# Third layer norm of a decoder layer: centred tokens go on without their inverse roots, which enter later

## The edit

The two tiles are centred (mean subtracted) as soon as their statistics are there, and turned, copied and used for the gate and all up projections in that form. The inverse root is computed behind the centring. It enters as the scale (negated) in the exponential of the gate's logits, now one activation for each tile; in the routing weights, for which ScalarE scales the scores into `score_r`; as its square in the shared expert's sum (relu squared is of degree two); and in the residual, where ScalarE scales `x` in place. The add of shared sum and residual becomes one `scalar_tensor_tensor` for each tile instead of one `tensor_tensor` for both. The unread matmuls ahead of the turning are 4 instead of 7. Expert inputs are `m_xt` times the weight as before; the weight now holds the root.

```diff
-WARM_NORM = 7
+WARM_NORM = 4
...
         for t in range(QT):
-            pe.wait_ge(norm_done, 2 * QT + t + 1)
+            pe.wait_ge(centred, t + 1)
             for c in range(KC):
                 mm = pe.transpose(ps[:, XT_BANKS[t], c * P:(c + 1) * P], x[:, t, c * P:(c + 1) * P], ident[:])
...
         act.wait_ge(gate_mm, 1)
-        act.activation(score_1[:].rearrange("p t e -> p (t e)"), ps[:, G_BANK, 0:QT * NE], ACT.Exp, scale=-1.0).then_inc(gexp_done, 1)
+        act.wait_ge(roots_ready, 1)
+        for t in range(QT):
+            act.activation(score_1[:, t, :], ps[:, G_BANK, t * NE:(t + 1) * NE], ACT.Exp, scale=root_neg[:, t:t + 1]).then_inc(gexp_done, 1)
+
+        act.wait_ge(score_done, 1)
+        for t in range(QT):
+            act.activation(score_r[:, t, :], score[:, t, :], ACT.Copy, scale=x_rstd[:, 2, t:t + 1]).then_inc(scaled, 1)
+        for t in range(QT):
+            act.activation(x[:, t], x[:, t], ACT.Copy, scale=x_rstd[:, 2, t:t + 1]).then_inc(whole, 1)
...
-        variances(2)
-        normalise(2, [ps[:, Y_BANK, t * D:(t + 1) * D] for t in range(QT)], x)
+        for t in range(QT):
+            dve.wait_ge(x_st, QT * 2 + t + 1)
+            dve.bn_aggr(x_moments[:, 2, t, :], x_stats[:, 2, t, :]).then_inc(var_done, 1)
+        for t in range(QT):
+            dve.wait_ge(var_done, QT * 2 + t + 1)
+            dve.tensor_scalar(x[:, t, :], ps[:, Y_BANK, t * D:(t + 1) * D], x_moments[:, 2, t, 0:1], None, ALU.subtract).then_inc(centred, 1)
+        link(dve.tensor_scalar(x_var[:, 2], x_moments[:, 2, :, 1], EPS, None, ALU.add))
+        dve.wait_ge(root_done, 3)
+        inverse_roots(dve, link, x_var[:, 2], x_rstd[:, 2], x_work, link)
+        dve.tensor_scalar(root_neg[:], x_rstd[:, 2], -1.0, None, ALU.mult).then_inc(roots_ready, 1)
+        dve.tensor_tensor(root_sq[:], x_rstd[:, 2], x_rstd[:, 2], ALU.mult).then_inc(roots_ready, 1)
...
-        dve.wait_ge(gexp_done, 1)
+        dve.wait_ge(gexp_done, QT)
         link(dve.tensor_scalar(score_1[:], score_1[:], 1.0, None, ALU.add))
-        link(dve.reciprocal(score[:], score_1[:]))
+        dve.reciprocal(score[:], score_1[:]).then_inc(score_done, 1)
+        dve.wait_ge(score_done, 1)
         link(dve.tensor_tensor(score_b[:], score[:], pair(e_bias), ALU.add))
...
-        dve.tensor_tensor(weight[:], score[:], chosen[:, 0], ALU.mult).then_inc(weight_done, 1)
+        dve.wait_ge(scaled, QT)
+        dve.tensor_tensor(weight[:], score_r[:], chosen[:, 0], ALU.mult).then_inc(weight_done, 1)
...
         dve.wait_ge(down_mm, 1)
-        dve.tensor_tensor(result[:], ps[:, DOWN_BANKS[0], :].rearrange("p (t d) -> p t d", t=QT), x[:], ALU.add).then_inc(add_done, 1)
+        dve.wait_ge(roots_ready, 2)
+        for t in range(QT):
+            dve.wait_ge(whole, t + 1)
+            add = dve.scalar_tensor_tensor(result[:, t], ps[:, DOWN_BANKS[0], t * D:(t + 1) * D], root_sq[:, t:t + 1], x[:, t], ALU.mult, ALU.add)
+        add.then_inc(add_done, 1)
```

More of the change, by code:

```diff
@@ L199, in decoder_layer @@
     x_work = m.sb("x_work", [P, 5, QT])
+    root_neg, root_sq = (m.sb(n, [P, QT]) for n in ("root_neg", "root_sq"))
     pick = m.sb("pick", [H, H, HP])
@@ L229, in decoder_layer @@
          "gate_and_bias": ([P, (KC + 1) * NE], F32), "numbers": ([P, NE], F32), "score": ([P, QT, NE], F32),
-         "score_1": ([P, QT, NE], F32), "score_b": ([P, QT, NE], F32), "best": ([P, QT, 8], F32), "best_at": ([P, QT, 8], U32),
+         "score_1": ([P, QT, NE], F32), "score_r": ([P, QT, NE], F32), "score_b": ([P, QT, NE], F32), "best": ([P, QT, 8], F32), "best_at": ([P, QT, 8], U32),
          "chosen": ([P, TOPK, QT, NE], F32), "weight": ([P, QT, NE], F32), "weight_rows": ([NE, NQ], F32), "weight_all": ([P, NE - BY_PE, NQ], F32),
@@ L234, in decoder_layer @@
     (stage_0, w_self, x_t, k_hl, q_hl, bv, k_h0, k_l0, val_0, m_xt, routed_t, relu, hidden, s_relu, s_hidden, part, result, normed, select,
-     shared_w, gate_and_bias, numbers, score, score_1, score_b, best, best_at, chosen, weight,
+     shared_w, gate_and_bias, numbers, score, score_1, score_r, score_b, best, best_at, chosen, weight,
      weight_rows, weight_all, ident_b) = (places[n] for n in (
          "stage_0", "w_self", "xT", "k_hl", "q_hl", "bv", "k_h0", "k_l0", "val_0", "moe_xT", "routed_t", "relu", "hidden", "s_relu", "s_hidden",
-         "part", "result", "normed", "select", "shared_w", "gate_and_bias", "numbers", "score", "score_1",
+         "part", "result", "normed", "select", "shared_w", "gate_and_bias", "numbers", "score", "score_1", "score_r",
          "score_b", "best", "best_at", "chosen", "weight", "weight_rows", "weight_all", "ident_b"))
@@ L297, in decoder_layer @@
         "up_mm relu_done hid_done down_mm part_done add_done stored")
+    centred, roots_ready, scaled, score_done, whole = m.sems("centred roots_ready scaled score_done whole")
     acc_mm, rows_out, *all_in = m.sems("acc_mm rows_out all_in0 all_in1")
@@ L493, in _ @@
         for t in range(QT):
-            sp.wait_ge(norm_done, 3 * QT + t + 1)
+            sp.wait_ge(norm_done, 2 * QT + t + 1)
             sp.dma_start(out[t * P:(t + 1) * P], normed[:, t, :]).then_inc(stored, 16)
```

## What the kernel has to compute

```python
def _layernorm(x, axis=-1, eps=1e-05):
    m = jnp.mean(x, axis=axis, keepdims=True)
    v = jnp.var(x, axis=axis, keepdims=True)
    return (x - m) / jnp.sqrt(v + eps)

x = _layernorm(x + cross_attention(x, ctx_1024, ...))
x = _layernorm(x + moe_forward(x, gate_w, expert_bias, w_up, w_down, shared_w_up, shared_w_down))

def moe_forward(x, ...):                      # 8 experts, the best 2 for each token, hidden width 352
    scores = jax.nn.sigmoid(xf @ gate_w.T)
    _, sel = jax.lax.top_k(scores + expert_bias, 2)
    routed_in = xf[token] * score_of_its_expert      # scaled ahead of the expert
    h = jnp.square(jax.nn.relu(routed_in @ w_up[e].T))          # bf16
    routed_out = h @ w_down[e].T
    hs = jnp.square(jax.nn.relu(xf @ shared_w_up.T))            # f32
    return sum_of_routed_out + hs @ shared_w_down.T
```

## Where the time went without the edit

| | |
|---|---|
| median of 3 runs (lowest to highest) | 245.75 us (244.43 to 258.37) |
| the profiled execution | 244.57 us |
| its span on the slowest core, core 0 | 242.8 us |
| spans of the other cores | 237.9 to 242.6 us |
| granted clock of the cores | 0.981 to 0.989 |
| busy on core 0: TensorE matmul, VectorE, ScalarE | 221.1 us (91%), 157.8 us (65%), 125.9 us (52%) |
| chain of work that ended last: TensorE, VectorE, ScalarE | 67%, 8%, 5% |

### One profiled run, no edit

The page is one execution under the profiler, slowest core; times in us unless marked ns, Lnnn a source line. Parts: engine busy times, 40 slices in busy tenths (PEclk is TensorE's granted clock), DMA queues, the critical chain, the costliest instruction groups (busy, mean ns, idle before and its releaser), DMA issues.

```text
span 242.8 us, 6289 instructions; the slowest of 8 cores (237.9 to 242.8 us)
## 1 busy us (share of the span) xinstructions
PE 221.1 (91%) x2508; PEld 169.9 (70%) x2510; DVE 157.8 (65%) x306; ACT 125.9 (52%) x248; POOL 77.7 (32%) x93
## 2 busy tenths in 40 slices
PE   6599995999997899999889999999999999999980
PEld 6368784988886668877677777677776775877760
DVE  3181952677778986623739947969887487546754
ACT  2124655898897975641436356545446441014871
POOL 6045235432473450451126726133880000000000
PEclk9979999799999999999999999999999999999997
DMA  5899978887989770400000000050599600003001
GB/s 135 218 370 160 200 167 255 246 191 224 266 197 342 216 238 12 159 16 0 0 3 3 3 3 3 3 175 16 134 152 172 140 3 3 0 1 111 0 0 43
DMA packets 17350, 27.78 MB, mean 114 GB/s; under 512 B 1733, under 2 KB 12746, under 8 KB 17066
## 3 DMA queue, kind: packets, MB, share of 16 engines
q1 hardware_dynamic: 15402, 23.72, 34.4%
q0 software_dynamic: 1488, 2.88, 7.6%
q10 hardware_dynamic: 432, 0.79, 1.2%
HBM read 22.14 MB, written 6.56 MB: 118 GB/s over the span
## 4 chain that ended last, share of the span: by engine, by line
PE 67%; DMA 12%; DVE 8%; ACT 5%; issue 4%; SPq 2%; DVEq 0%; ACTq 0%
PE ps L899 12%; PE ps L880 11%; DMA scratch_r<-r_sb 7%; PE ps L683 5%; PE ps L741 4%; PE ps L706 4%; DMA xT<-in_xT 4%; PE ps L928 3%; PE ps L844 3%; PE ps L912 3%; PE ps L653 3%; PE ps L624 2%; PE ps L982 2%; PE ps L755 2%; PE ps L998 2%
## 5 line engine op out<-in xcount | busy, mean ns | idle before, releaser
L1233 ACT ACTIVATE probs<-ps 128x1024 f32<-128x1024 f32 x32 | 31.0, 1022 | 25.0 <-PE ps L880 25.0
L1480 DVE TENSOR_SCALAR probs<-probs 128x1024 f32<-128x1024 f32 x32 | 25.2, 797 | 15.9 <-ACT probs L1233 15.9
L538 POOL TENSOR_TENSOR key<-rot_a,rot_b 128x256 f32<-128x256 f32 x16 | 14.3, 891 | 55.6 <-DVE rot_b L1350 55.4
L899 PE MATMUL ps<-probs,val 128*32 128x256 f32 x512 | 30.9, 382 | 0.5 <-DVE probs L1480 0.5
L553 POOL TENSOR_TENSOR k_l<-key,k_h 128x512 fp32r<-128x512 f32 x16 | 21.9, 1370 | 18.9 <-ACT k_h L1115 18.9
L1367 DVE CUSTOM_DVE_ANT_0 sc<-ps,bias 128x512 f32<-128x512 f32 x32 | 21.5, 682 | 7.8 <-DMA bias<-scratch_r 5.2
L880 PE MATMUL ps<-q,k_h 32*128 32x256 f32 x512 | 25.1, 290 | 0.8 <-ACT q L1200 0.7
L1138 ACT ACTIVATE probs<-sc,neg_max 128x512 f32<-128x512 f32 x32 | 23.3, 728 | 3.7 <-PE ps L741 2.6
L880 PEld LDWEIGHTS ps<-q,k_h 32*128 32x128 f32 x512 | 19.0, 185 | 6.5 <-issue 5.3
L899 PEld LDWEIGHTS ps<-probs,val 128*32 128x32 f32 x512 | 15.0, 109 | 11.2 <-DVE probs L1480 0.9
L741 PE MATMUL ps<-ident,probs 128*128 128x128 f32 x128 | 19.6, 276 | 3.0 <-DVE probs_t L1375 2.5
(11 more groups left out here) (182 smaller groups left out, 466.4 us busy)
## 6 DMA issues: line engine op xcount, KB each, us to landing
scratch_r<-r_sb SPq DMA_DIRECT2D x12, 384.0 KB, 4.3
bias<-scratch_r SPq DMA_DIRECT2D x8, 384.0 KB, 4.5
bias<-scratch_r SPq DMA_DIRECT2D x8, 256.0 KB, 4.0
kst<-k_hl SPq DMA_DIRECT2D x12, 128.0 KB, 5.8
moe_up<-in_upT POOLq DMA_DIRECT2D x4, 352.0 KB, 9.3
ctx_in<-in_ctx SPq DMA_DIRECT2D x4, 256.0 KB, 10.7
stage<-in_xWkv SPq DMA_DIRECT2D x2, 512.0 KB, 9.1
trig<-in_trig SPq DMA_DIRECT2D x4, 256.0 KB, 5.9
```

The costliest lines, as they stand in the source:

```text
L899: mm = pe.matmul(ps[h * XR:(h + 1) * XR, XO_BANK, part * NQ:(part + 1) * NQ], val[:, 2 * j + kk_, o:o + XR], probs_2[:, (2 * d + h // 2) % ...
L1233: act.activation(probs_2[:, b % PROBS], ps[:, 2 * a:2 * a + 2, :], ACT.Exp, scale=XD ** -0.5).then_inc(exp2_done, 1)
L1480: dve.tensor_scalar(probs_2[:, b % PROBS], probs_2[:, b % PROBS], CLIP_HI, CLIP_LO, ALU.min, ALU.max).then_inc(clip_done, 1)
```

## Forecast, written ahead of the run

A serial path (statistics, root, tokens, turning, gate, weights) was taken to bound the kernel at about 209 to 217 us. Gain 1.2 - 0.05 - 0.05, about 1.1 us, from 245.1 gave 244.0 us, between 243.0 and 245.3.

## On the chip

The edit saved 0.78% of the run time.

Over 21 executions of each kernel, side by side, the ratio of the new time to the old is 0.9922, with a 95% interval of 0.9894 to 0.9951. Of 245 us that is 1.9 us less (1.2 to 2.6). The medians over all 21 are 244.8 us after and 247.43 us before; both hold executions in which the cores of one die ran at a lower clock, and the ratio leaves those out. The profiled execution took 243.1 us, against 244.57 us.

The account below looks back on a forecast made before the run.

Parts of the forecast that it names:

- The mechanism: Ahead of turning: root and refinements leave the serial path, about 1.25 us; unread matmuls cut from 14 pieces to 8.
- The turning starts 1.2 us earlier: Turning of the tokens starts at about 210.75 us instead of 211.97; gate and turned copies move with it.
- The roots are ready before the logits: On VectorE behind the centring: roots done at about 212.1 us, logits at about 212.8, so no wait.
- The second exponential fills the slack of 0.19 us, 0.05 us lost: Behind the gate: one more activation of about 0.18 us about fills TensorE's slack at the weights; 0.05 us lost.
- The longer add, 0.05 us charged: Add of 0.69 us becomes two of perhaps 0.45, delaying the next square 0.2 us, taken to be spare.
- The sum of 1.1 us: Net gain over the kernel: 1.2 - 0.05 - 0.05, about 1.1 us; the rest, bound by TensorE, moves forward unchanged.
- The time of 244.0 us: Whole kernel: forecast from 245.1 us, the middle of the two lower of three runs; range 243.0 to 245.3.
- The way to a slower kernel: TensorE idles before the first centred tile or at the weights, clock drops: about 248 us; slower by over 2%: 0.02.

## Afterwards

### Why the prediction was right or wrong

The main cause of the measured gain: the inverse root (ScalarE's logarithm and exponential, three refinements and their semaphores) has left the path from the cross-attention's sum to the experts, and three unread matmuls that hid it have left with it. "The stretch", from the start of the norm statistics behind the cross-attention to the start of the last layer norm's output, fell from 30.66 to 29.36 us on all 8 cores. Each part alone gives nothing: with 7 unread matmuls kept, the changed kernel's stretch was 30.64 us; with only the unread matmuls cut to 4, it stayed at 30.66 us on six cores and rose to 32.3 us on two.

- *The mechanism*, root and refinements off the path, matmuls cut so that TensorE is free as the first centred tile comes: right.
- *The turning starts 1.2 us earlier*: this is the step that failed, by its size. Measured 1.36 us, and 1.41 us at the gate. That the unread matmuls set the moment was right: with one fewer the turning started only 0.11 us sooner, and the stretch was 0.05 us shorter. But the prediction held TensorE for 1.87 us from the first of their 8 pieces (208.88 to 210.75), and they held it for 1.73 us (208.71 to 210.44); that is the 0.14 us. The other 0.05 us came in the turning: before, the first weight load had waited 0.31 us for the tokens and began together with the first matmul, and the copy of the turned tokens began 0.47 us behind that; now the load begins 0.11 us ahead of the matmul, and the copy 0.42 us behind it.
- *The roots are ready before the logits*: right, at 211.54 us against 212.41.
- *The second exponential fills the slack of 0.19 us, 0.05 us lost*: too small. It was taken to add 0.18 us; the two take 0.42 us for 0.18, so 0.24. Each takes 0.26 us with its scale read from a tile, where one for both tiles with a fixed scale took 0.18. Of the slack only 0.14 us could be used, since TensorE starts 0.05 us behind the weights even when it waits for them. Its gain of 1.41 falls to 1.30 at the turning of the weights: 0.11 us lost.
- *The longer add, 0.05 us charged*: it took 0.88 us for 0.69, and nothing of it reached the end. TensorE's gain stays at 1.29 us behind it and at the end. It used up the room there: the down projection behind it is now released by VectorE's square.
- *The sum of 1.1 us*: 1.30 us measured in the stretch. In it the gain up to the gate was 0.21 us too low, the loss at the exponential 0.06 us too low, and the 0.05 us for the add was not lost. Of the whole time 1.1 us would be a ratio of 0.9955, just outside 0.9894 to 0.9951; 1.30 us is 0.9947, inside. The direction was right, the size of the gain too small.
- *The time of 244.0 us* is 0.8 us below the median of 244.8, but this closeness is no test of the sum: it starts from 245.1 us, and over the 21 executions beside the changed kernel the one before had a median of 247.43.
- *What the sum did not hold*: the other 0.6 us of the measured 1.9. Its interval reaches down to 1.2 us, so no second effect of the change is needed, and none was shown. Whether the places of the new tiles in memory give some of it stays open: the kernel before with these tiles declared and unused had a ratio of 0.996 (0.9931 to 0.9988) with a stretch of 30.65 to 30.66 us, and at equal granted clock its spans are 0.15 us shorter, with an interval from 0.49 us shorter to 0.18 us longer.
- *The way to a slower kernel*, idle TensorE and a lower clock: it didn't come here, since the gap that it needs never opened (the clock stays 1.00), but it is real. With the unread matmuls cut to 4 and the root left on the path, TensorE idled 1.2 us at just this place, and on two of eight cores the clock was then at half for some 3.5 us, which cost 1.7 us each.

### What to carry to other kernels

A scale that a linear operation carries through can be computed behind it, but unread matmuls that bridged the wait for it then hold the queue themselves: cut them by as much as the wait shrinks. Here three were cut with the wait, and a fourth one cut brought only 0.05 us more. Cutting them without shortening the wait gained nothing on six cores and cost 1.7 us on two. Read a small change as the length of the touched stretch from a fixed event, on every core. In the kernel before that agrees to 0.03 us over cores and chips, while its whole time went from 246.07 to 250.29 us over 26 executions on one chip, more than the change.

### What the runs showed of the hardware

An idle time of TensorE of 1.2 us, between stretches in which it was busy, was followed on two of eight cores by about 3.5 us at the 1.2 GHz level, and not at all on the other six with the same instructions (granted clock 1.00 there). The lower clock came some 1.5 to 2.5 us behind the gap, when TensorE was busy again. So it slowed the first part of the shared up projection, to 3.33 and 3.38 us for 1.97, and on one of the two cores the gate's matmuls before it (1.30 us for 1.03), but not the turning.
